# Cross-attention block: in-group projections as 64-row tile products with two banks exchanged

## The diff under test

The projections within the groups are merged by twos (256 columns each become two banks of 256) and computed in half arrays: rows 0 to 63 of the contraction chunk feed one bank while rows 64 to 127 feed the other; then, in a second half, the banks are exchanged, so that each bank gets both halves of the rows. The first half of a job ("part") runs at the end of one group, the second half 0.9 groups on, after the second score of its group. The two banks are a wide slot, held from the first half to the eviction; the narrow ring carries no projection any more in the groups. Evictions take 512 elements in place of 256. The turning of q and k ("rope") is placed one group later. There are 56 quarter jobs in PLAN before, and 28 jobs of two halves after.

```diff
@@ -35,10 +35,10 @@
 
 AHEAD = 4
 LEAD = 3
-PLAN = [(18, (26, 27, 28, 30), (), (3, 12), (9, 10, 11, 14, 16, 17, 18, 19), ()),
-        (None, (), (4, 5, 6, 7, 9, 10, 11, 12), (7, 16), (18, 19, 20, 22, 23, 24, 25, 27), (13, 14, 15, 16)),
-        (-6, (3, 4, 6, 7), (13, 14, 15, 16, 17, 18, 19, 20), (), (), (8, 10, 11, 12)),
-        (None, (), (), (), (), (8, 10, 11, 12))]
+PLAN = [(18, (26, 28), (), (3, 12), (9, 11, 16, 18), ()),
+        (None, (), (4, 6, 9, 11), (7, 16), (18, 20, 23, 25), (13, 15)),
+        (-6, (3, 6), (13, 15, 17, 19), (), (), (8, 11)),
+        (None, (), (), (), (), (8, 11))]
 
 
 def final(order, *begin):
@@ -85,6 +85,10 @@
         first, last = max(8 * (quad - 1) - LEAD, 0), 8 * quad - LEAD
         todo = maxes(quad)[AHEAD if quad == 1 else 0:]
         timed += [(first + (last - first) * n / (len(todo) - 2), j) for n, j in enumerate(todo[:-2])] + [(last - 0.01, todo[-2]), (last + 0.1, todo[-1])]
+    whole = [(t, j) for t, j in timed if j[0] in ("q", "k", "v", "oP")]
+    timed = [(t, j) for t, j in timed if j[0] not in ("q", "k", "v", "oP")]
+    for t, j in whole:
+        timed += [(t, ("part", *j)), (t + 0.9, j)]
     timed.sort(key=lambda x: x[0])
     late = 1 + max(int(t) for t, j in timed if j[0] in ("max", "nm", "mxt"))
@@ -92,11 +96,14 @@
 
         here = [j for t, j in timed if int(t) == g]
         tops, rest = [[j for j in here if (j[0] == "max") == is_max] for is_max in (True, False)]
+        starts, ends = [j for j in rest if j[0] == "part"], [j for j in rest if j[0] in ("q", "k", "v", "oP")]
+        rest = [j for j in rest if j not in starts + ends]
         if g >= late:
             return [("job", ("pair", g)), ("score", 4 * g + 2), ("score", 4 * g + 3), ("weigh", g - 1)] + [("job", j) for j in rest]
-        steps = [("score", 4 * g)] + [("job", j) for j in tops[:1]] + [("score", 4 * g + 1)] + [("weigh", g - 1)] * (g > 0)
+        steps = [("score", 4 * g)] + [("job", j) for j in tops[:1] if not ends] + [("score", 4 * g + 1)]
+        steps += [("job", j) for j in tops[:1] * bool(ends) + ends] + [("weigh", g - 1)] * (g > 0)
         steps += [("score", 4 * g + 2)] + [("job", j) for j in tops[1:2]] + [("score", 4 * g + 3)]
-        return steps + [("job", j) for j in tops[2:] + rest]
+        return steps + [("job", j) for j in tops[2:] + starts + rest]
 
     steps = [steps_of(g) for g in range(GROUPS)]
     after = [("moments", 0), ("warm", GROUPS), ("out", QUADS - 1), ("warm", GROUPS + 1), ("oT1", B - 1), ("warm", GROUPS + 2), ("oP1", B - 1, 0), ("tile0", 0), ("oP1", B - 1, 1), ("warm", GROUPS + 3)]
@@ -190,11 +197,17 @@
 
     BY_DVE = {("rope", 0, 2), ("rope", 0, 0)}
 
+    in_groups = {j for now in group_steps for what, j in now if what == "job"}
+
+    def by_row_halves(j):
+
+        return j[0] in ("q", "k", "v", "oP") and j in in_groups
+
     def turned_by_dve(j):
         return ("rope", j[1], 2 if j[0] == "q" else j[2]) in BY_DVE
 
     def on_pe(j):
-        return j[0] in ("xT", "q", "k", "v", "max", "mxt", "out", "oT", "oT0", "oT1", "oP", "oP0", "oP1", "warm")
+        return j[0] in ("xT", "part", "q", "k", "v", "max", "mxt", "out", "oT", "oT0", "oT1", "oP", "oP0", "oP1", "warm")
 
     def on_act(j):
         return j[0] in ("w", "xT", "v", "mxt", "oT", "oT0", "oT1", "root0") or j[0] == "xn" and j[1] > 0 or (j[0] in ("q", "k") and not turned_by_dve(j))
@@ -219,7 +232,7 @@
     pe_no, act_no, dve_no, pool_no = counted(on_pe), counted(on_act), counted(on_dve), counted(on_pool)
 
     def in_ring(j):
-        return j[0] in ("q", "k", "v", "mxt", "score", "oP") or j[0] == "out" and j[1] < QUADS - 1
+        return j[0] in ("q", "k", "v", "mxt", "score", "oP") and not by_row_halves(j) or j[0] == "out" and j[1] < QUADS - 1
 
     def emptied_by_act(j):
         return j[0] in ("v", "mxt") or j[0] in ("q", "k") and not turned_by_dve(j)
@@ -228,14 +241,18 @@
     for now in group_steps:
         ring += [("score", j) if what == "score" else j for what, j in now if what == "score" or what == "job" and in_ring(j)]
     ring_no = {j: n for n, j in enumerate(ring)}
-    wide_slot, wide_before, held = {}, {}, None
+    wide_slot, wide_before, held, newest = {}, {}, None, 1
     for j in order:
         if j[0] == "pair" or on_pe(j) and not in_ring(j) and j[0] != "warm":
             if j[0] == "oP1":
                 wide_slot[j], wide_before[j] = held, None
                 continue
-            n = len(wide_slot) % 2 if held is None else 1 - held
-            wide_slot[j] = n
+            if j[0] in ("q", "k", "v", "oP"):
+                newest = wide_slot[j] = wide_slot["part", *j]
+                wide_before[j] = None
+                continue
+            n = 1 - newest if held is None else 1 - held
+            newest = wide_slot[j] = n
             wide_before[j] = next((i for i in reversed(list(wide_slot)[:-1]) if wide_slot[i] == n), None)
             if j[0] == "oP0":
                 held = n
@@ -620,7 +637,9 @@
                 block_of = ("rope", b, part)
                 if set_before(block_of):
                     act.wait_ge(*sets_stored(set_before(block_of)))
-                dst, src = turn_a[set_of(b, part)][:, eo, cols], slot[:, cols]
+                dst, src = turn_a[set_of(b, part)][:, eo, cols], slot[:, cols] if not by_row_halves(j) else slot[:, :, 0:D]
+                if by_row_halves(j):
+                    dst = dst.rearrange("p (i n) -> p i n", i=2)
             elif kind == "v":
                 b, g, n = j[1:4]
                 if b < 2:
@@ -628,7 +647,11 @@
                 else:
                     act.wait_ge(pv_done, 32 * (b - 1))
                 kts = range(4 * g + 2 * n, 4 * g + 2 * n + 2)[slice(j[4], j[4] + 1) if j[4:] else slice(0, 2)]
-                dst, src = vaug[b % 2][:, kts.start:kts.stop, :, 0:DK], slot[:, columns(j[4:])].rearrange("p (k h d) -> p k h d", k=len(kts), h=H)
+                dst = vaug[b % 2][:, kts.start:kts.stop, :, 0:DK]
+                if by_row_halves(j):
+                    src = slot[:, :, 0:D].rearrange("p k (h d) -> p k h d", h=H)
+                else:
+                    src = slot[:, columns(j[4:])].rearrange("p (k h d) -> p k h d", k=len(kts), h=H)
             else:
                 quad = j[1]
                 if quad > 0:
@@ -803,9 +826,9 @@
                                                rec[:, :].rearrange("p (q h e) -> p q h e", q=QT, e=1).to_broadcast([P, QT, 4, DK]),
                                                ALU.mult)
             elif kind == "oP":
-                b, n, i = j[1:]
-                xb = xt[:, QT * b + 2 * n + i, :]
-                last = nc.vector.tensor_tensor(xb, slot[:, columns((i,))], xb, ALU.add)
+                b, n = j[1:]
+                xb = xt[:, QT * b + 2 * n:QT * b + 2 * n + 2, :]
+                last = nc.vector.tensor_tensor(xb, slot[:, :, 0:D], xb, ALU.add)
             elif kind == "oP1":
                 b, n = j[1:]
                 xb = xt[:, QT * b + 2 * n:QT * b + 2 * n + 2, :]
@@ -848,6 +871,28 @@
             for n, (a, c, k) in enumerate(passes):
                 last = nc.tensor.matmul(out, left(a, k), right(c, k), start=n == 0, stop=n == len(passes) - 1)
             return last
+
+        def product_by_row_halves(slot, swap, left, right):
+
+            passes = [(a, c, k) for a, c in ((0, 0), (0, 1), (1, 0)) for k in range(KC)]
+            for n, (a, c, k) in enumerate(passes):
+                for i in range(2):
+                    bank, rows = i ^ swap, slice(HALF * i, HALF * i + HALF)
+                    last = nc.tensor.matmul(slot[:, bank, 0:D], left(bank)(a, k)[rows], right(bank)(c, k)[rows],
+                                            start=(swap, n) == (0, 0), stop=(swap, n) == (1, len(passes) - 1))
+            return last
+
+        def project_by_row_halves(j, swap):
+
+            kind, slot = j[0], slot_of(j)
+            if kind == "q":
+                return product_by_row_halves(slot, swap, lambda i: weight("q", slice(P * j[2], P * j[2] + P)), lambda i: transposed("xT", columns((i,))))
+            if kind == "k":
+                return product_by_row_halves(slot, swap, lambda i: weight("k", slice(P * j[3], P * j[3] + P)), lambda i: context(j[2], columns((i,))))
+            tile_of = lambda i: slice(P * (2 * j[-1] + i), P * (2 * j[-1] + i) + P)
+            if kind == "v":
+                return product_by_row_halves(slot, swap, lambda i: context(j[2], tile_of(i)), lambda i: weight("v"))
+            return product_by_row_halves(slot, swap, lambda i: transposed("oT", tile_of(i)), lambda i: weight("o"))
 
         def weight(w, cols=slice(0, D)):
             return lambda a, k: (w_hi, w_lo)[a][w][:, k, cols]
@@ -921,8 +966,15 @@
                     for t in range(QT):
                         last = nc.tensor.transpose(slot[:, k, P * t:P * t + P], xn[:, t, P * k:P * k + P], ident[:, :])
             elif kind in ("q", "k", "v", "oP"):
-                project_inputs(j)
```

(20 more changed lines are left out.)

## The computation

```python
query = rope(split_heads(layernorm(x) @ w_q.T))
key_  = rope(split_heads(ctx @ w_k.T))
value = split_heads(ctx @ w_v.T)
scores = einsum('bhqd,bhkd->bhqk', query, key_) / sqrt(16)
scores = where(mask == 0, -10000.0, scores)
attn = softmax(scores, axis=-1)
x = x + merge_heads(einsum('bhqk,bhkd->bhqd', attn, value)) @ w_o.T
x = x + ffn_block(layernorm(x), ...)   # second block, unchanged
```

## Where the time went without the edit

| | before |
|---|---|
| median of 3 runs | 772.14 us |
| profiled execution, its time | 772.66 us |
| its span | 770.9 us |
| PE / DVE / ACT busy over the span | 90% / 73% / 64% |
| 220 to 300 us: PE, DVE, ACT busy of 80 us | 79.32, 66.27, 62.86 us |
| 300 to 380 us: PE, DVE, ACT busy of 80 us | 79.25, 66.60, 61.28 us |
| granted clock of TensorE, 220 to 380 us | 1.00 |
| 82 to 480 us: weight loads of narrow L974 idle until ACT probs L643 was done | 53.0 us |
| 82 to 480 us: weight loads of wide L935 idle until DVE mx L781 was done | 8.2 us |

### One profiled run, no edit

One profiled execution on the slowest core, in us unless ns is written; L12 is line 12 of the kernel. 1 busy time (PEld: TensorE's weight loads), 2 busy tenths in 40 slices (PEclk: granted clock), 3 DMA queues, 4 the chain that ended last, 5 costly groups with the idle time before them and its releaser, 6 DMA issues. The chain is left out here.

```text
span 770.9 us, 13563 instructions
## 1 busy us (share of the span) xinstructions
PE 695.1 (90%) x4426; PEld 430.2 (56%) x4426; DVE 559.9 (73%) x919; ACT 494.9 (64%) x984; POOL 355.3 (46%) x262
## 2 busy tenths in 40 slices
PE   3278899999999999999998999889977879999996
PEld 2266444444444444444343433657767879999995
DVE  4998788788879788887988982468975435656553
ACT  2022577878777887777777678566645057676773
POOL 4957744962211293359488900000066603544444
PEclk9769799999999999999999999999989899999999
DMA  9575278577586554258868710189357446533321
GB/s 262 204 247 186 105 252 272 139 242 247 178 287 164 145 182 165 86 181 288 278 240 270 257 51 2 41 291 419 84 106 278 131 109 143 93 36 37 39 27 21
DMA packets 59719, 130.73 MB, mean 170 GB/s; under 512 B 8868, under 2 KB 26308, under 8 KB 58196
## 3 DMA queue, kind: packets, MB, share of 16 engines
q1 hardware_dynamic: 33364, 72.86, 28.4%
q0 software_dynamic: 16848, 35.95, 18.1%
q10 hardware_dynamic: 9440, 21.06, 9.2%
HBM read 80.80 MB, written 69.39 MB: 195 GB/s over the span
## 5 line engine op out<-in xcount | busy, mean ns | idle before, releaser
L781 DVE TENSOR_REDUCE mx<-wide 128x2 f32<-128x1024 f32 x256 | 307.1, 1222 | 57.9 <-PE wide L935 56.5
L643 ACT ACTIVATE probs<-narrow 128x512 f32<-128x512 f32 x492 | 266.0, 599 | 78.0 <-PE narrow L974 76.1
L974 PE MATMUL narrow<-qst,kst 51*128 51x512 f32 x492 | 186.0, 452 | 1.5 <-DMA qst<-mxp 0.8
L935 PE MATMUL wide<-kst,qst 49*128 49x512 f32 x512 | 170.8, 458 | 8.7 <-DVE mx L781 5.2
L974 PEld LDWEIGHTS narrow<-qst,kst 51*128 51x128 f32 x492 | 79.8, 187 | 134.1 <-ACT probs L643 53.0
L989 PE MATMUL values<-probs,vaug 128*17 128x512 f32 x1024 | 136.9, 607 | 1.4 <-ACT probs L643 0.8
L1739 POOL DMA_INDIRECT out<-res,token x39 | 60.7, 1558 | 93.6 <-DMA out<-res,token 59.6
L935 PEld LDWEIGHTS wide<-kst,qst 49*128 49x128 f32 x512 | 70.5, 189 | 20.8 <-DVE mx L781 12.5
L1271 POOL DMA_DIRECT2D out<-xt x4 | 5.5, 1376 | 115.8 <-DVE xt L1466 115.8
L1764 ACT ACTIVATE h_hi<-narrow 128x512 fp32r<-128x512 f32 x39 | 23.4, 599 | 41.3 <-PE narrow L1844 41.3
L474 POOL TENSOR_TENSOR turn_b<-turn_a,tab 128x1024 f32<-128x1024 f32 x10 | 24.1, 2410 | 45.0 <-ACT turn_a L637 44.4
(11 more groups left out here) (291 smaller groups left out, 1364.3 us busy)
## 6 DMA issues: line engine op xcount, KB each, us to landing
list_rows<-in_w ACTq DMA_DIRECT2D x56, 342.0 KB, 5.9
kst<-k_pieces SPq DMA_DIRECT2D x14, 784.0 KB
k_pieces<-turn_a SPq DMA_DIRECT2D x16, 512.0 KB, 4.4
w_hi<-w_hi SPq DMA_DIRECT2D x16, 512.0 KB, 11.1
w_lo<-w_lo SPq DMA_DIRECT2D x16, 512.0 KB, 11.8
turn_a<-in_w POOLq DMA_DIRECT2D x11, 512.0 KB, 5.2
w_hi<-turn_b POOLq DMA_DIRECT2D x11, 512.0 KB, 2.9
w_lo<-turn_a POOLq DMA_DIRECT2D x11, 512.0 KB, 4.5
```

The source lines that it names most:

```text
L643: nc.scalar.activation(probs[:, n % NP, :], score_bank(n), ACT.Exp, scale=DK ** -0.5).then_inc(exp_done, 1)
L781: last = nc.vector.tensor_reduce(mx[quad % 2][:, qt, :, hp, kh], slot[:, :, :], axis=AX.X, op=ALU.max)
L935: last = nc.tensor.matmul(slot[:, i, :], qst[u % 3][r:r + R_MAX, h, P * qt:P * qt + P], kst[u % 3][r:r + R_MAX, h, 512 * kh:512 * kh + 512 ...
L974: nc.tensor.matmul(score_bank(n), kst[u % 3][r:r + R_ALL, h, P * kt:P * kt + P], qst[u % 3][r:r + R_ALL, h, :], start=True, stop=True).the ...
```

## Timing with the edit

Change in run time: +1.3%.

The changed kernel takes 783.47 us (median of 10 runs, 778.03 to 790.69) against 772.68 us (10 runs, 766.91 to 780.55) of the kernel before: ratio 1.0134, 95% interval 1.0085 to 1.0183. It is 10.8 us slower, where 763 us was forecast.

A forecast was written before the change was run, and what follows sets the result against it. The prediction took TensorE to bound the kernel between 82 and 480 us: 0.3 us off each of 56 pieces, some 17 us, about half arriving, 772 - 9 = 763 us, between 753 and 781 us 8 times in 10.

The forecast's parts named there:

- TensorE sets the pace in periods with a projection: Between 82 and 480 us TensorE was taken to set the pace, so a saving there moves the rest of the program forward.
- The busy share of 79.3 of 80 us: TensorE's busy time in the profile table between 82 and 480 us, beside 66 for VectorE and 62 for ScalarE.
- a product in half arrays beside scores saves 0.3 us per piece: Quarter projections between score pairs: about 1.0 us falls to about 0.7, without the tile-form passage; 56 pieces, some 17 us.
- a group with a job now takes 3.24 us and would fall to 2.9: Groups with a projection job: 3.24 us falls to 2.9, close to what VectorE and ScalarE need with their evictions.
- The held wide slot: Each of 28 jobs holds one wide slot for a group; two exposed 0.5 us reductions per job add 28 us: 783 us.
- about half of 17 us would arrive: Of some 17 us of TensorE's time saved over 56 pieces, about half, 9 us, was expected to shorten the kernel.
- the 2.44 us that two reductions take in a group: VectorE's two reductions per group, 2 x 1.22 us, given as a reason that not all of the saving arrives.

## Afterwards

### Why the prediction was wrong

The change made the kernel 1.3% slower (783.47 against 772.68 us), where 763 us and a gain were forecast.

**The main cause** is where the two halves of a job lie and what they hold, and not how they are computed: both fall between the same two products of probabilities and values, and the wide slot that they hold makes a max product wait. A period is the time from one such product to the next, and a piece one half of a job, or the quarter projection that stood in its place. Per job, over the two periods that it touches:

| | us per job | shown by |
|---|---|---|
| both pieces between the same two value products (the burst) | +0.43 | jobs in these places in whole-array products and narrow banks: 4.22 + 2.65 against 2 x 3.22 |
| the next max product waits for the reduction that still reads the only free wide slot | +0.52 | reductions cut from 1221 to 690 ns: period 4.17 to 3.65, none lost in the kernel before (3.22 stays) |
| half arrays save the change of tiles | -0.57 | 4.22 in whole-array products against 3.65 in half arrays without the wait |
| sum | +0.38 | 4.17 + 2.65 = 6.82 against 6.44 |

The three terms are differences between plain periods of four kernels, and so they add up to 0.38 by themselves. What checks them is the time, and roughly at that: 28 jobs times 0.38 us are 10.6 us, and 10.8 were measured, with an interval of 6.6 to 14.1. How the loss splits depends on the order of the steps. With whole-array products the held slot costs 0.15 us (4.37 against 4.22), and half arrays then save 0.20 (4.37 against 4.17), since longer products hide part of the wait.

The kernel in the new places alone, with everything else as before, took 787.14 us, 2.1% over the kernel before. With reductions over half the keys the changed kernel took 760.25 and the kernel before 762.55 us: without the wait the loss is gone, and the gain just covers the cost of the places (3.65 + 2.65 = 6.30 against 6.44 us).

Point by point:

- **That TensorE sets the pace in periods with a projection:** right. With shorter reductions these stayed at 3.22 us in the kernel before, and a second piece in the same period added its full 1.00 us. For all of 82 to 480 us, as the prediction had it, it does not hold: a period without a piece takes 2.65 us in every run, and TensorE waits in it for ScalarE. The busy share of 79.3 of 80 us did not show these waits.
- **That a product in half arrays beside scores saves 0.3 us per piece:** right in size. The six pairs of products plus the passage to the next scores take 0.70 to 0.78 us against 1.0, and 0.57 us per job arrive once the wait is gone. The Trainium skill states the mechanism, in "TensorEngine Tiling (Array Packing)", Key Properties: a change of tiling mode drains TensorE. This trace agrees: in the kernel before six whole-array products worth 0.72 us open a gap of 1.0 us between scores, and six pairs of half-array products one of 0.78.
- **The step that failed: "a group with a job now takes 3.24 us and would fall to 2.9".** It treats the work as spread as before, one piece in each period. But the half at the end of one group and the half after the second score of the next have no product with the values between them, so both fall into one period and none into the next. A period without a piece does not go below 2.65 us, though TensorE is not full in it: there a score load waits up to 0.51 us for ScalarE to empty a narrow bank, and the product with the values 0.31 us for its exponentials. The 0.57 us that one piece adds to a period (3.22 against 2.65) is less than its 1.0 us of TensorE, because 0.4 us fit into that slack; two pieces in one period use the slack once (4.22 us, where the same two in two periods add 2 x 0.57). That is 28 x 0.43 = 12 us, which the prediction did not have at all. Reading the order of the steps would have shown it.
- **The held wide slot** was named as the strongest way to a slower kernel, and priced at 28 us (two exposed reductions of 0.5 us per job). It is real, but there is one wait per job: 28 x 0.52 = 15 us. That its 783 us meets the measured time is partly luck, since the 12 us of the burst fill the gap. The Trainium skill, in "TensorEngine Tiling (Array Packing)", Gotcha 1: PSUM Pressure, says that different row tiles write to different PSUM banks. This case agrees: a job now needs two banks at once, one of the two wide slots, from one group into the next, at 0.52 us per job.
- **That about half of 17 us would arrive:** about 16 us arrived (28 x 0.57), and 27 us of new costs came with them. That not all would arrive was argued from the 2.44 us that two reductions take in a group. Such a sum says nothing on when one slot comes free or on which period a piece falls into.

The two costs are not independent. With the second half moved behind the product with the values each period had one piece, and the kernel was still 1.7% slower than the kernel before: the slot was held across that product, and the two periods took 3.47 and 3.63 us, 7.10 together against 6.82. With the halves back to back no max product fell into the hold. The burst stayed and the second half began 0.24 us late, so the long period took 3.93 us, and the kernel 782.09 us; of its loss of 10.6 us (782.09 against 771.52) the periods explain 4, and the rest stays open. Whether another order of scores, maxima and halves would keep the 16 us was not tried.

### What to carry to other kernels

Where a schedule alternates engines in short periods, price a moved piece of work by the period that it falls into: what is filled in each period now, and what its floor is without the piece. A saving on the busiest engine is easily lost when its pieces come to lie less evenly than before: 0.43 us per job here, against 0.57 saved. A job that accumulates over a longer time also holds its PSUM slot longer; with two slots in rotation, a product that needs the one left waits until it has been read. The price is the reader's time less what the writer can do meanwhile: 0.52 us of a reduction of 1.22 us here, and 0.15 us where longer products filled the time.

### What the runs showed of the hardware

- Half-array products in pairs of 256 columns follow each other at 0.12 us per pair (rows of two pairs start 0.23 to 0.24 us apart: 277.11 and 277.34 in the changed kernel, then the scores at 277.58). That is as fast as one whole-array product of the same columns, 0.12 us in the kernel before, although each pair needs two weight loads.
- When the two row halves exchange their banks with nothing between (with the second half directly behind the first), the first row of the second half starts 0.47 us behind the last row of the first in place of 0.23; with scores between the halves there is no such pause. No run here tells whether it is the bank or the accumulation that is waited for.
- A shorter reduction was worth 10 us to the kernel before as well (772.35 to 762.55 us), although VectorE was busy for 73% of the span only and TensorE waited for it in few places.
